# Fused time mixing and mixture of experts: two of three slot-group turns, and part of the vector engine's head, are placed inside the first period

**Trace summary.** One profiled execution on the slowest core, in us unless ns is written; L12 is line 12 of the kernel. 1 busy time (PEld: TensorE's weight loads), 2 busy tenths in 40 slices (PEclk: granted clock), 3 DMA queues, 4 the chain that ended last, 5 costly groups with the idle time before them and its releaser, 6 DMA issues.

```text
span 359.4 us, 7208 instructions
## 1 busy us (share of the span) xinstructions
PE 324.9 (90%) x2338; PEld 285.0 (79%) x2338; DVE 266.8 (74%) x888; ACT 169.4 (47%) x312; POOL 193.0 (54%) x204
## 2 busy tenths in 40 slices
PE   6969794959999999999999999999999999988990
PEld 2656553549988979999879699999999889978890
DVE  6699899597866777978788778988445788676524
ACT  1635533526453544554535455545455453545304
POOL 4164258761054463224453865855777555878762
PEclk9999998798999999999999999999999999999996
DMA  7938943342003114211111545213137512111152
GB/s 198 242 61 129 279 132 103 100 108 60 21 22 107 32 52 121 77 37 34 49 44 32 184 118 124 67 38 103 59 100 206 85 29 61 35 50 42 46 169 74
DMA packets 61248, 32.63 MB, mean 91 GB/s; under 512 B 15995, under 2 KB 58823, under 8 KB 61210
## 3 DMA queue, kind: packets, MB, share of 16 engines
q1 hardware_dynamic: 55322, 23.43, 26.8%
q0 software_dynamic: 4256, 7.94, 7.7%
q10 hardware_dynamic: 1632, 0.79, 0.8%
HBM read 19.01 MB, written 13.69 MB: 91 GB/s over the span
## 4 chain that ended last, share of the span: by engine, by line
PE 54%; DVE 16%; issue 11%; POOL 8%; DMA 5%; ACT 3%; POOLq 0%; DVEq 0%; SPq 0%; ACTq 0%
PE ps_o L777 16%; POOL slot_rows L1515 5%; DVE prod L1309 3%; PE bank L621 3%; PE bank L631 2%; PE pair0g L760 2%; PE bank L633 2%; PE bank L738 2%; PE pair1g L760 2%; PE bank L601 2%; DMA slot_in<-slot_rows 2%; DVE kv_sb L1125 2%; PE pair0g L762 2%; PE pair0g L761 2%; PE ps_o L574 1%
## 5 line engine op out<-in xcount | busy, mean ns | idle before, releaser
L777 PE MATMUL ps_o<-proj_sb,hidden 128*104 128x128 f32 x768 | 96.3, 273 | 1.1 <-DVE o_sb L1321 1.0
L1515 POOL DMA_INDIRECT slot_rows<-x_rows,row_to x64 | 72.7, 1136 | 41.9 <-DVE prod L1309 24.7
L777 PEld LDWEIGHTS ps_o<-proj_sb,hidden 128*104 128x104 f32 x768 | 90.1, 170 | 2.6 <-ACT hidden L973 1.4
L1567 POOL DMA_INDIRECT picked<-expert_rows,row_from x48 | 50.0, 1041 | 35.4 <-DVE prod L1309 24.8
L966 ACT ACTIVATE gate_s<-pair0g,bgate_sb 128x308 f32<-128x308 f32 x64 | 33.1, 517 | 72.7 <-PE pair0g L762 71.2
L1309 DVE SCALAR_TENSOR_TENSOR prod<-pair1h,bfc_sb,gate_s 128x308 f32<-128x308 f32 x64 | 34.1, 534 | 22.8 <-ACT gate_s L966 22.6
L973 ACT ACTIVATE hidden<-prod 128x616 f32<-128x616 f32 x64 | 45.5, 711 | 9.2 <-DVE prod L1309 9.1
L1491 POOL TENSOR_TENSOR rstd<-shifted,power 128x4 f32<-128x4 f32 x24 | 25.3, 1055 | 37.3 <-DVE shifted L1078 37.1
L1309 DVE SCALAR_TENSOR_TENSOR prod<-pair0h,bfc_sb,gate_s 128x308 f32<-128x308 f32 x64 | 34.1, 533 | 14.8 <-ACT gate_s L966 13.9
L966 ACT ACTIVATE gate_s<-pair1g,bgate_sb 128x308 f32<-128x308 f32 x64 | 32.9, 514 | 24.6 <-PE pair1g L762 24.0
L760 PE MATMUL pair1g<-slotT_hi,gate_hi 128*128 128x308 f32 x64 | 26.1, 408 | 3.2 <-DVE prod L1309 3.1
(11 more groups left out here) (236 smaller groups left out, 744.0 us busy)
## 6 DMA issues: line engine op xcount, KB each, us to landing
slot_in<-slot_rows SPq DMA_DIRECT2D x20, 260.0 KB, 3.7
expert_rows<-o_sb SPq DMA_DIRECT2D x24, 156.0 KB
x_in<-in_L_attn_h SPq DMA_DIRECT2D x4, 512.0 KB, 5.6
x_rows<-in_L_ffn_w_gate SPq DMA_DIRECT2D x8, 256.0 KB, 3.9
x_rows<-in_L_ffn_w_c_fc SPq DMA_DIRECT2D x8, 256.0 KB, 4.1
proj_sb<-in_L_ffn_w_c_proj SPq DMA_DIRECT2D x8, 256.0 KB, 5.3
out<-picked SPq DMA_DIRECT2D x12, 128.0 KB, 2.8
slot_rows<-slot_in SPq DMA_DIRECT2D x5, 260.0 KB, 6.8
```

The costliest lines, as they stand in the source:

```text
L777: mm = nc.tensor.matmul(ps_o[0:PART, P * part:P * part + P], hidden[:, e % 2, c, PART * part:PART * part + PART], proj_sb[:, e, c, :], sta ...
L1515: nc.gpsimd.indirect_dma_start(out=slot_rows, out_offset=bass.IndirectOffsetOnAxis(ap=row_to[:, c:c + 1], axis=0), in_=x_rows[:, b, c // K ...
L1567: nc.gpsimd.indirect_dma_start(out=picked[:, j, k, :], out_offset=None, in_=expert_rows[b % 2], in_offset=bass.IndirectOffsetOnAxis(ap=row ...
```

**Starting point.**

| | before |
|---|---|
| median of 3 runs | 360.77 us (360.67 to 362.88) |
| the profiled execution | 361.08 us |
| its span | 359.4 us |
| granted TensorE clock, mean | 0.978 |
| TensorE matmul busy | 324.9 us (90%) |
| VectorE busy | 266.8 us (74%) |
| GpSimd busy | 193.0 us (54%) |
| ScalarE busy | 169.4 us (47%) |

**Reference program.**

```
# h: (4, 1024, 128): four batches of 1024 tokens, 128 features
for i in range(2):                       # two time-mix layers
    normed = layer_norm(out) * w + b
    k, v, r = normed @ Wk.T, normed @ Wv.T, sigmoid(normed @ Wr.T)
    state[t] = 0.95 * state[t-1] + 0.05 * (k * v)[t]
    out = out + (r * state) @ Wo.T
x = layernorm(h + out)
# mixture of experts: 8 experts, top 2, capacity int(1.2*2*1024/8) = 307 slots per expert and batch
probs, expert, place = route(x @ router_w + router_b)
slots = scatter(x, expert, place)        # per batch (8 experts, 307 slots, 128)
hid = silu((slots @ w_fc + b_fc) * (slots @ w_gate + b_gate))    # 512 wide
o = hid @ w_proj + b_proj
out = layernorm(x + sum_k probs[k] * o[expert[k], place[k]])
```

**Patch.**

- The head of TensorE, ScalarE and VectorE handles slot group 0 alone. Groups 1 and 2 of batch 0 follow at points 0 and 1 of the first period, on all three engines; in later periods nothing happens at those two points, since groups 0 to 2 of a later batch are handled at points 28 to 30 of the period before, as they were.
- VectorE's head loses the two statistics blocks of batch 2 and the two low parts of expert 7. They run in the first period: at points 2 and 7 the statistics, at points 3 and 10 the low parts.
- VectorE's head gains the first half of batch 1's last normalization, `("norm", 1, 4)`, which stood at point 0 of the first period.
- The first product's wait for all low parts of VectorE becomes a wait at the first point of each expert, for that expert's low parts.

```diff
@@ TENSOR_HEAD, SCALAR_HEAD (their last entries)
-               ..., ("slots", 0, 0), ("slots", 0, 1), ("slots", 0, 2)]
+               ..., ("slots", 0, 0)]
@@ VECTOR_HEAD (its last entries)
-               ("scan", 1, 3), ("low", 6, 0), ("low", 6, 1), ("stats", 1, 4), ("stats", 1, 5), ("low", 7, 0),
-               ("low", 7, 1), ("stats", 2, 0), ("stats", 2, 1), ("slots", 0, 0), ("slots", 0, 1),
-               ("slots", 0, 2)]
+               ("scan", 1, 3), ("low", 6, 0), ("low", 6, 1), ("stats", 1, 4), ("stats", 1, 5), ("norm", 1, 4),
+               ("slots", 0, 0)]
...
+VECTOR_FIRST = {2: [("stats", 2, 0)], 3: [("low", 7, 0)], 7: [("stats", 2, 1)], 10: [("low", 7, 1)]}
...
-SLOT_TURNS = {6: (0, 3), 18: (0, 4), 28: (1, 0), 29: (1, 1), 30: (1, 2)}
+SLOT_TURNS = {0: (0, 1), 1: (0, 2), 6: (0, 3), 18: (0, 4), 28: (1, 0), 29: (1, 1), 30: (1, 2)}
@@ hidden_pair
-                    pe.wait_ge(vector_low_made, 2 * (E - LOW_BY_POOL))
                     pe.wait_ge(x_added, step(1, 3))
+                if j == 0 and e >= LOW_BY_POOL and not later(b):
+                    pe.wait_ge(vector_low_made, 2 * (e + 1 - LOW_BY_POOL))
@@ period, on TensorE, ScalarE and VectorE alike
-                        if b + ahead < B:
+                        if b + ahead < B and (b == 0 or point > 1):
                             turn_slots(b + ahead, g)
@@ period on VectorE
                         for name, n in VECTOR_ROUTE.get(point, ()):
-                            stages[name](b + 1, n)
+                            if (b, name, n) != (0, "norm", 4):
+                                stages[name](b + 1, n)
+                    if b == 0:
+                        for name, ahead, n in VECTOR_FIRST.get(point, ()):
+                            stages[name](ahead, n)
```

More of the change, by code:

```diff
@@ L50 @@
                ("turn", 1, 2), ("turn", 1, 3), ("kvr", 1, 2), ("kvr", 1, 3), ("carry", 1, 2), ("out", 1, 2),
-               ("carry", 1, 3), ("out", 1, 3), ("slots", 0, 0), ("slots", 0, 1), ("slots", 0, 2)]
+               ("carry", 1, 3), ("out", 1, 3), ("slots", 0, 0)]
 SCALAR_HEAD = [("turned", 0, 0), ("turned", 0, 1), ("k", 0, 0), ("high", 0, 0), ("r", 0, 0), ("k", 0, 1),
@@ L60 @@
                ("k", 1, 3), ("r", 1, 3), ("high", 7, 0), ("high", 7, 1), ("added", 1, 2), ("added", 1, 3),
-               ("slots", 0, 0), ("slots", 0, 1), ("slots", 0, 2)]
+               ("slots", 0, 0)]
 VECTOR_HEAD = [("stats", 0, 0), ("stats", 0, 1), ("norm", 0, 0), ("norm", 0, 1), ("kv", 0, 0), ("scan", 0, 0),
```

**Estimate beforehand.** The prediction took TensorE to bound the kernel from the first product on. Its terms, -0.5 + 0.9 + 0.6 = +1.0 us, led from 360.8 to 361.8 us, with a range of 360.2 to 363.4 us.

**Outcome.** Run time went up by 1.2%.

The changed kernel took 365.3 us in the median of 6 runs (363.88 to 366.63), the kernel before 360.93 us (360.50 to 362.88): a ratio of 1.0116, 95% interval 1.0090 to 1.0141. It is slower by 1.2%, about 4.4 us. In the profiled execution the changed kernel took 364.21 us with a span of 362.5 us, 3.1 us more than the span before; its mean granted clock was 0.974, before 0.978.

A forecast was written before the change was run, and what follows sets the result against it.

The forecast's parts named there:

- An earlier first product: Head: with VectorE's statistics and expert 7's low parts gone, group 0's low part starts about 0.5 us earlier; -0.5 us.
- The two turns between products: First points: turns of groups 1 and 2, which filled a TensorE wait, now stand between products at 0.44 us each; +0.9 us.
- VectorE's added blocks: First points: 4.2 us more VectorE work overfills it; points wait for the product two points back, stalling TensorE; +0.6 us.
- The other side that the prediction named: First points: turns and VectorE's blocks slip into waits between the first products, leaving only the earlier start; 360.3 us.

**Why the prediction was wrong.**

The main cause of the measured outcome: TensorE's turns of slot groups 1 and 2 were taken out of a wait in which they cost about 0.1 us and set between the first products; the wait stayed, TensorE sat idle in it for 1.4 us, and its clock then stayed at 1.2 GHz for 6.8 us instead of 3.4. From the first product to that of point 4 this takes 8.13 us instead of 5.64. With TensorE's turns alone put back into the head, it takes 5.59 us, and the median falls from 365.17 to 362.57 us in runs on one chip.

The prediction had the direction, +1.0 us to 361.8, and a range that ended at 363.4. Its terms, beside what was measured:

- **An earlier first product, -0.5 us.** The size was right: VectorE's low part begins as soon as the high part is ready, and the first product starts 0.45 us earlier. The reason was only half of it. The prediction put the first product down to VectorE alone, but in the kernel before TensorE came to it straight from the turn of group 2, which had waited for its transfer. With VectorE's blocks moved alone, the first product started 2.85 us after the turn of group 0, against 2.62 before and 2.05 after the whole change; with the turns moved alone, 2.39. So the gain hung on taking the turns out of the head as well, the step that cost the most.
- **The two turns between products at 0.44 us each, +0.9 us.** This is the step that failed. The 0.44 us was read at a place where the granted clock was 1.00, and the turns were moved to one where it is 0.50; there they took 0.71 us each from start to start, 1.42 us together, where the turn that was read takes 0.35 us by the same measure. The profile of before had the sign of it: a granted clock of 0.84 between 81 and 90 us, which the prediction used only to say that TensorE was busy.
- **A term that was missing altogether: the same products at a lower clock, +1.27 us.** The turns in the head were also what kept TensorE working after its 3.7 us wait for the slots. Without them the half clock lasted 6.8 us instead of 3.4, and the products of points 1 and 2 took 3.22 us instead of 1.95. Five filler matmuls in the gap, with all the moved work left where the change puts it, brought the half clock back to 3.4 us, the two products to 1.87 us and the two turns to 0.83 us. The Trainium skill states the principle on the page "TensorE: Matmul & The Clock Gate", section "What's actually happening": "the default state is throttled, and activity releases the throttle." This trace agrees: the clock was back 1.3 to 2.2 us after the first product when turns or fillers had filled the gap ahead of it, and 5.1 to 6.1 us after it when TensorE had been idle there.
- **VectorE's added blocks, +0.6 us of stalls.** The size was a little low and the mechanism right for half of it: between points 4 and 12 the kernels with those blocks take 18.75 to 18.88 us (but for one trace in which the clock fell again) where the kernels without them take 18.03 or 18.04, so 0.7 to 0.8 us. Of the 0.84 us in the changed kernel, 0.40 come from a point that waits for the product two points back, as was predicted, and 0.43 from routing matmuls that wait for a copy on ScalarE, which itself came late behind a product of VectorE. Moved alone, the blocks left the median at 361.72 us, beside 361.47 us for the kernel before.

The measured terms add up to the trace: -0.45 for the start, +1.42 for the turns, +1.27 for the products of points 1 and 2 and -0.20 for what lies between the product of point 2 and point 4, a short wait of before among it, make +2.04 us at point 4; +0.84 us to point 12 makes +2.88. With the 0.4 us at the border of the last two periods and some hundredths the last product stands 3.4 us behind, and a tail that was 0.3 us shorter leaves the 3.1 us by which the two profiled spans differ.

The medians differ by more, 4.4 us. In a second trace of the changed kernel the clock fell once more at 92.5 us, and that execution took 1.6 us more up to point 12. That this happens in many executions would fit their mean granted clock, 0.967 to 0.969 against 0.975 for the kernel before, but that mean counts falls anywhere in the kernel, and a second fall in the first period was seen in one trace only; what brings it about was not tried. So the runs explain the 2.9 us up to point 12 of the first trace; the 0.4 us at the period's border and what the medians lose beyond the traces stay open. The loss with the turns moved alone (0.5%) and with VectorE's blocks moved alone (0.1%) adds up to less than that of the change as a whole (1.0 to 1.2%); with intervals of 0.25 to 0.4% to either side of each, it is open whether the two make each other worse.

The other side that the prediction named, that turns and blocks would slip into waits between the first products, had no room: in the 8.13 us from the first product to point 4 TensorE was busy for 8.13 in the first trace and for 7.98 in the second.

**What to carry to other kernels.**

Work that stands in a wait can be free there and dear elsewhere: before taking it out, ask what the engine does instead, and whether the wait itself becomes shorter. Price moved TensorE work by rows from the stretch that it goes to, at that stretch's granted clock, and where the clock falls in a wait, count what TensorE does between the wait and the dense work as part of the return of the clock. An early start is worth little if the first microseconds run at half speed: here 0.45 us was won and 2.5 us paid. And before counting on such a start, look at everything that must be done ahead of it: VectorE's part was ready earlier as soon as its blocks were moved, but without moving TensorE's turns nothing came of it.

**What the runs showed of the hardware that was not expected.**

The clock fell in the changed kernel's second trace at 92.5 us although TensorE had been busy for 5.68 of the 6 us up to 92 us, and had waited for no more than 0.2 us at a time, for VectorE's normalization and for ScalarE's copy. In its first trace TensorE was busy for all of the 6 us up to 92 us, waited 0.2 us at 92.4, and the clock, back since 87.3 us, stayed at 1.00. With the fillers TensorE was busy for only 5.45 of the same 6 us, with a wait of 0.39 us in them, and the clock stayed at 1.00 as well; so the busy time of that stretch does not sort these traces. So one and the same program takes 1.6 us more or less by whether the clock holds in a stretch that looks full; single executions of the changed kernel lay between 362.58 and 366.63 us.
